# Four-layer graph network: how many bucket scatters of layer 0's first pass GpSimd keeps under way

### What is the reference?

```python
def weighted_midpoint_spmm(x_hyp, c, rows, cols, vals):
    gamma = 2.0 / jnp.clip(1.0 - c * jnp.sum(x_hyp * x_hyp, axis=-1, keepdims=True), EPS)
    gx = gamma * x_hyp
    num = jax.ops.segment_sum(vals[:, None] * gx[cols], rows, num_segments=N_NODES)
    den = jax.ops.segment_sum(vals * (gamma[:, 0] - 1.0)[cols], rows, num_segments=N_NODES)[:, None]
    ...
    return mobius_scalar_mul(0.5, two_mean, c)

x = _layernorm(x + _L0_gnn_ref(x, src, dst, edge_weight), axis=-1)   # rows=src, cols=dst
x = _layernorm(x + _L1_gnn_ref(x, src, dst, ...), axis=-1)
x = _layernorm(x + _L2_gnn_ref(x, src, dst), axis=-1)
x = _layernorm(x + _L3_gnn_ref(x, edge_index, ...), axis=-1)
```

### What was edited?

Before, each scatter counted on the semaphore of its group buffer, one of three, and Pool issued it as soon as its group's indices were there. Now it counts on one of two semaphores, for even and for odd chunks, and Pool issues it only when all earlier scatters of the same parity have landed, so that at most one scatter of each parity, two in all, is under way. In the loop this wait is made with `apart`, the wait and a semaphore increment behind it. ScalarE waits for the same group as before, g-3, now on both semaphores.

```diff
-        scattered = [sem(f"scattered{k}") for k in range(3)]
+        scattered = [sem("scattered_even"), sem("scattered_odd")]
...
         def extra_windows(eng, body, begin=None):
 
-            for n in range(3):
-                eng.wait_ge(scattered[n], 16 * KC * len(range(n, NG, 3)))
+            for n in range(2):
+                eng.wait_ge(scattered[n], 16 * KC // 2 * NG)
...
                 for k in range(KC):
+                    landed = KC // 2 * g + k // 2
+                    if not isinstance(g, int):
+                        apart(pool, scattered[k % 2], 16 * landed)
+                    elif landed:
+                        pool.wait_ge(scattered[k % 2], 16 * landed)
                     pool.indirect_dma_start(
                         out=bucket_rows, out_offset=bass.IndirectOffsetOnAxis(ap=idx[:, s, k:k + 1], axis=0),
-                        in_=rows0[:, s % 3, k, :], in_offset=None).then_inc(scattered[s % 3], 16)
+                        in_=rows0[:, s % 3, k, :], in_offset=None).then_inc(scattered[k % 2], 16)
...
             def weigh(g, s, turn):
-                after(act, scattered[s % 3], 16 * KC * (2 * turn + s // 3))
+                for n in range(2):
+                    after(act, scattered[n], 16 * KC // 2 * (g - 2))
```

### What did one profiled run look like?

One profiled execution on the slowest core, in us unless ns is written; L12 is line 12 of the kernel. 1 busy time (PEld: TensorE's weight loads), 2 busy tenths in 40 slices (PEclk: granted clock), 3 DMA queues, 4 the chain that ended last, 5 costly groups with the idle time before them and its releaser, 6 DMA issues. The chain is left out here.

```text
span 6567.3 us, 121958 instructions
## 1 busy us (share of the span) xinstructions
PE 4954.3 (75%) x31703; PEld 3376.3 (51%) x31704; DVE 3660.8 (56%) x13167; ACT 2371.1 (36%) x7333; POOL 4224.9 (64%) x4233
## 2 busy tenths in 40 slices
PE   2676677777777699739999834861999994999996
PEld 1444445545444488716655533761565553665555
DVE  5787777777777677753343365337334336224334
ACT  3344445555666588831111011434111103111104
POOL 1677777777777600047777766765777774777773
PEclk6888888898999899969999866995999996999998
DMA  8765566676687688779986412764666664666663
GB/s 197 160 125 128 129 137 142 151 160 165 164 174 183 164 238 237 201 239 294 284 247 200 157 41 77 205 188 149 194 201 206 203 205 135 198 200 207 200 199 92
DMA packets 984635, 1178.63 MB, mean 179 GB/s; under 512 B 226974, under 2 KB 848654, under 8 KB 984245
## 3 DMA queue, kind: packets, MB, share of 16 engines
q1 hardware_dynamic: 480450, 715.24, 39.4%
q0 software_dynamic: 132000, 264.37, 13.5%
q10 hardware_dynamic: 371794, 194.27, 11.3%
HBM read 795.90 MB, written 365.24 MB: 177 GB/s over the span
## 5 line engine op out<-in xcount | busy, mean ns | idle before, releaser
L925 POOL DMA_INDIRECT work<-table,src_t x2097 | 2003.0, 955 | 676.6 <-issue 627.4
L1504 PE MATMUL pp<-shared 128*128 128x504 bf16 (+6 forms) x9990 | 1922.9, 346 | 247.2 <-DVE shared L2058 133.3
L962 POOL DMA_INDIRECT bucket_rows<-work,idx x1564 | 1594.4, 1019 | 507.5 <-issue 445.1
L1504 PEld LDWEIGHTS pp<-shared 128*128 128x128 bf16 x9990 | 947.9, 100 | 1059.0 <-issue 142.3
L1391 PE MATMUL pp<-acc 128*128 128x130 f32 x3128 | 514.9, 315 | 340.4 <-ACT work L1105 327.9
L2042 DVE TENSOR_TENSOR acc<-acc,pp 128x80 f32 x525 | 125.1, 238 | 1122.9 <-PE pp L1487 1105.5
L1487 PE MATMUL pp<-work 128*128 128x80 f32 x4194 | 567.2, 280 | 172.7 <-DMA work<-table,src_t 157.3
L1391 PEld LDWEIGHTS pp<-acc 128*128 128x128 f32 x3128 | 467.9, 219 | 444.7 <-ACT work L1105 343.9
L1487 PEld LDWEIGHTS pp<-work 128*128 128x128 f32 x4194 | 551.4, 197 | 276.7 <-DMA work<-table,src_t 219.6
L1131 ACT ACTIVATE shared<-pp 128x490 bf16<-128x490 f32 (+11 forms) x1128 | 541.5, 556 | 166.0 <-PE pp L1435 131.4
L1200 ACT ACTIVATE shared<-shared 128x128 bf16<-128x128 f32 x555 | 168.8, 304 | 999.8 <-DVE shared L2049 627.8
(11 more groups left out here) (408 smaller groups left out, 7840.3 us busy)
## 6 DMA issues: line engine op xcount, KB each, us to landing
shared<-bucket_rows SPq DMA_DIRECT2D x220, 520.0 KB
shared<-counts SPq DMA_DIRECT2D x126, 882.0 KB
shared<-counts SPq DMA_DIRECT2D x126, 840.0 KB
acc<-rel_rows SPq DMA_DIRECT2D x391, 128.0 KB
work<-table,src_t POOLq DMA_INDIRECT x2097
expert_rows<-zeros ACTq DMA_DIRECT2D x65, 516.0 KB
shared<-counts SPq DMA_DIRECT2D x42, 798.0 KB
shared<-counts SPq DMA_DIRECT2D x42, 787.5 KB
```

What stands on the lines that cost most here:

```text
L925: pool.indirect_dma_start(out=msg[:, i % SLOTS, k, :], out_offset=None, in_=table, in_offset=bass.IndirectOffsetOnAxis(ap=src_t[:, at:at + ...
L962: pool.indirect_dma_start(out=bucket_rows, out_offset=bass.IndirectOffsetOnAxis(ap=idx[:, s, k:k + 1], axis=0), in_=rows0[:, s % 3, k, :], ...
L1504: i = pe.matmul(bank[c][:, 0:COLS[n]].rearrange("p (k w) -> p k w", w=PACK * w), x3(b, h)[:, part3, :], ring[:, q % RING, 0:TB * COLS[n]]. ...
```

### How fast was the old version?

| | us |
|---|---|
| median of 3 runs | 6569.18 |
| lowest, highest | 6568.18, 6574.28 |
| the profiled execution, its time | 6569.03 |
| its span in the profile | 6567.3 |

### What did the forecast say?

The prediction took Pool's scatters in layer 0's first pass as the bound: 1564 at 2.4 us make 3720 us instead of 2095, about 1630 us more than 6570. Predicted 8200 us, range 7450 to 8900.

### Faster or slower?

Slower: a run takes 18.2% more time than it did.

| | before | after |
|---|---|---|
| median, us | 6570.52 | 7766.9 |
| lowest, highest, us | 6560.43, 6574.85 | 7752.48, 7785.38 |
| ratio | | 1.1822 (95% interval 1.1807 to 1.1836) |

The change costs 1196 us. These lines of the page of after answer to those of before: the engines' busy time, and Pool and DMA in 40 slices, of 194 us each.

What follows compares the result with a forecast made beforehand.

Steps and rivals of the forecast that it cites:

- Pool sets the pace: First pass of layer 0: Pool bounds it with 1564 scatters of 1.34 us each and rarely waits for ScalarE.
- ScalarE's wait for landed rows has slack: First pass of layer 0: ScalarE idles until rows of three groups back have landed, since Pool and the landings are behind it.
- the added time goes to the end one to one: Everything after the first pass waits for the last scatter, so the pass's loss, about 1630 us, is added to the end.
- The formula: Pool's scatters, first pass: two take at least one issue, gap and landing; (0.96 + 0.30 + 3.5) / 2 = 2.4 us each.
- 3.5 us: Landing time assumed for a scatter in the first pass, with other transfers sparser as the groups come more slowly.
- The cost of 1630 us: Added time forecast for the first pass: 1564 scatters at 2.4 us, 3720 us instead of 2095.
- two readings of 4.1 and 5.4 us in the middle of the pass: Landing times read mid-pass, from the last scatters' ends in two groups to ScalarE going on, if groups are matched rightly.
- The lower reading: End of the first pass: last scatter's end to Pool going on, landing at most 2.9 us, about 2.5 without the handshake.
- the way to no loss: First pass: landings under 1.4 us once only two compete still cover the issue; time stays 6570 us; chance of same 0.02.

### Why the prediction held in direction and range, and where its sum was off

**The main cause.** The change made the kernel 1196 us slower (7766.9 against 6570.5 us), because with only two scatters under way each pair lasts as long as a landing and the restart behind it, and in this pass the two together are longer than two issues: 4.20 us a pair against 2.68. Before, Pool set the pace, one scatter every 1.34 us, and was held up by a landing for 0.3 us in the whole pass; after, landings hold it up 789 times, 1404 us in all, and a scatter takes 2.10 us. The scatters' stretch grew by 1186 us, and what follows took as long as before (4302 against 4306 us). With three under way, and otherwise the same instructions, the kernel took 6983 us. The kernel before, given a wait and an increment ahead of each scatter that were never held up, took 6558 us, as without them (ratio 1.0001).

**What makes up the 1186 us,** by cutting one thing after the other in the changed kernel:

- Other transfers that lengthen the landings, 700 us, each of the cut kernels run once: with the count stores and the loads of each group cut to one partition the stretch fell from 3281 to 2581 us. The stores alone are 420 us of it, the loads alone 212 us. In the kernel before, cutting the stores changed the stretch by 27 us only: there Pool waited 0.3 us for landings in all. The landings show the burst: ScalarE mostly issues its store, and soon after it SyncE its loads, while a group's second scatter is on its way; its landing took 4.1 us on average, against 2.6 us for the fourth and 2.3 us where no other transfer ran.
- The loop's own instructions (register sums, waits of their own, increments), 228 us of the rest: with stores and loads cut and Pool's loop written out, 2581 became 2353 us. In the changed kernel with all its transfers, writing out the loop is worth more: 7384 us instead of 7767. Behind a landing that holds up Pool, a scatter of the loop starts after 0.80 us, one with a constant wait in itself after 0.27 us.
- What remains, 258 us (2353 against 2095). The scatters' own landing can hardly be most of it: undisturbed it took 2.3 us, with the restart of 0.27 a pair of 2.57 us, which is less than the 2.68 of before. By the starts in the two traces 183 of the 258 us lie ahead of the first scatter of each group (the times from the scatter before it sum to 725.5 us against 542.6), where a separate wait for the group's indices is left. That this wait is the cause is likely, but no run without it was made.

**Step by step.**

- That Pool sets the pace and ScalarE's wait for landed rows has slack: right. ScalarE's busy time in the pass hardly changed (1121 and 1138 us), and its wait grew from 764 to 2074 us without holding up Pool: Pool waited 7.6 us for indices.
- That the added time goes to the end one to one: right, 1186 of 1196 us.
- The formula, one issue, one gap and one landing for two scatters: right in form. The term that was mis-sized is the landing. The prediction put 3.5 us beside instruction and gap, for 2.4 us a scatter and 8200 us; the measured pair is 4.20 us (3281.3 / 781.5), which leaves 4.20 - 0.96 - 0.30 = 2.94 us. That is the whole difference: 0.28 us for each of 1564 scatters is 440 us, and 8200 - 440 is 7760. The cost of 1630 us was thus put over a third too high.
- Two errors partly cancel in that term, which is luck. The landings took 3.33 us on average from the start (of second and fourth scatters, for which the profile has them), 2.37 us behind the instruction, 1.1 less than the 3.5 put down; the restart behind a landing took 0.80 us instead of the gap of 0.30. Instruction, landing and restart make 0.96 + 2.37 + 0.80 = 4.13 us of the pair's 4.20.
- Where the 3.5 us came from: between two readings of 4.1 and 5.4 us in the middle of the pass and one of 2.5 us at its end. The readings in the middle took the wrong scatters for the last ones of their groups. Counted from the first scatter, four to a group, those at 1205.77 and 1210.92 us are the third of their groups; the fourth are these:

```profile
1207.03 1.06 POOL L962 DMA_INDIRECT bucket_rows<-work,idx  x1 [0.30 <-ACT idx L1119]
1212.48 0.96 POOL L962 DMA_INDIRECT bucket_rows<-work,idx  x1 [0.30 <-ACT idx L1119]
```

They end at 1208.09 and 1213.44 us, and ScalarE goes on at 1210.82 and 1217.60: 2.7 and 4.2 us. The releaser "ACT idx" in these rows does not mark the start of a group. These readings were also made with up to twelve scatters allowed under way and the DMA engines busy at 0.65; after the change the share is 0.39.
- The lower reading was too long as well. The last scatter of the changed kernel landed 2.3 us behind its start, 1.3 us behind its end, and Pool's next work began 3.0 us behind that end. So over half of the 2.9 us read before between the last scatter and Pool's next work was something else, presumably the handshake with VectorE.
- So the way to no loss, landings under 1.4 us once few compete, was nearer than the prediction allowed: undisturbed, landing and restart (2.3 + 0.27 us for a pair) fit into the pace of before. Even there it wasn't quite reached. At the written-out end, where nothing else moves, a pair takes 2.85 us ((3444.94 - 3424.99) / 7) and a scatter 1.43, against 1.34 before, for the wait of 0.9 us at each group's first scatter. In the pass as a whole it failed on the stores, the loads and the loop.
- Missed altogether: the cost of the added instructions. The prediction had no term for them, and as long as no wait blocks that is right. In a loop where waits block they add 357 us to the stretch (3281 against 2924). The 2.94 us above have this in them.

The Trainium skill, page "DMA: Bandwidth & Descriptors", section "Anatomy of one DMA — SWDGE (gpsimd) path", fits such a DMA as about 2.0 us plus its bytes at 436 GB/s, most of it the receipt of the write; for the 66,560 bytes of a scatter that is an estimate of 2.15 us. The shortest landing in the changed kernel is 2.3 us, which agrees roughly, and so do those at the written-out end, 2.3 to 2.5 us; the median over the pass is 3.0 and the longest 8.4 us, beside other transfers. The same page, section "Queues, rings and completion order", says that a DMA engine takes turns between its queues, a packet at a time. The runs fit that, though they don't show the turns themselves: with the stores of one queue and the loads of another cut, the stretch of the third queue's scatters fell by 420 and 212 us, with the engines' busy share at 0.39 only.

**What stays open.** Which of the loop's instructions costs the time, the register sum, the separate wait or the increment, was not separated; a register wait inside the scatter itself wasn't tried. Nor was a kernel without the separate wait for the indices at each group's first scatter, nor the kernel before with loads and stores cut, nor a single scatter under way. The landings of the first and third scatter of a group are not in the profile.

### What carries over to other kernels?

Before limiting how many DMAs an engine keeps under way, divide the landing time by the number allowed and compare it with the pace of issue: here the undisturbed landing of 2.3 us from the start would fit into two issues of 1.34 us, but the median of 3.0 us and the long ones beside other transfers do not, and 1404 us of waits came of it. A limit of this kind turns the contention of other queues, which deep issue hides, into time on the path; three under way took back 783 of 1196 us, and still cost 6%. Where an engine must wait inside a loop, look at what stands between the wait and the next issue: it is free until the wait blocks, and was worth 383 us here.

### What did the runs show of the hardware that was not expected?

- The same kind of added waits and increments cost nothing when the waits are open (6557.7 against 6555.8 us) and several hundred us when they block (7767 against 7384 us with constant waits in the instruction itself). From the landing that a scatter waited for to its start it takes 0.80 us with the loop's separate wait, in 694 of 713 scatters, and 0.27 us with a constant wait in the scatter, in six. Which mechanism makes the difference isn't shown.
- Landings are lengthened by other queues at a low busy share. With the DMA engines busy at 0.39 on average, cutting the other transfers brought the scatters' stretch from 3281 to 2581 us; the share averages over bursts that come once a group, next to the scatters. The second scatter of a group, beside the burst, landed after 4.1 us on average, the fourth after 2.6.
